# An attention and mixture-of-experts kernel on one core: GpSimd takes two of VectorE's last additions, and those additions, their scaling and the stores come in a new order

## The chip, the cores and the metric

The kernel runs on 1 core of a Trainium2 chip. The metric is the device time of one execution in microseconds (us). Beside the timed runs there is one profiled execution, whose trace gives every instruction's start and length.

## What is computed

The input is 2048 tokens of 256 numbers each. First comes a cross attention with a residual, then a mixture of 64 experts of which each token uses 8, again with a residual:

```
x = x + _L0_xattn_ref(_layernorm(x, axis=-1), ctx_2048, ctx_2048)
x = x + _L0_ffn_ref(_layernorm(x, axis=-1), router_weight, gate_proj, up_proj, down_proj)
...
h = silu(einsum('ecd,edi->eci', xe, gate_proj)) * einsum('ecd,edi->eci', xe, up_proj)
ye = einsum('eci,eid->ecd', h, down_proj)
contrib = where(valid[:, None], ye[se, posc], 0.0) * flat_w[order][:, None]
out = zeros((m, d), x.dtype).at[tok].add(contrib)
```

The last line matters here: each token's result is the sum of the outputs of its 8 experts, weighted, added to the token's row `x1`. Everything is float32.

## The kernel before

The tokens lie in 16 tiles of 128 rows. The first stage (`steps`) works through the tiles: attention, router, ranks, and a table of rows in memory. The second stage (`run`) works through the 64 experts: GpSimd gathers an expert's 128 rows, TensorE computes the expert, and the outputs go back to the tokens by three ways:

- Experts 0 to 13 ("hot") are given back by matmuls with 0/1 matrices during the second stage. VectorE adds these sums to `x1` (semaphore `comb_added`, which counts to 16 long before the end).
- Experts 14 to 61 are given back by GpSimd's indirect DMAs, which add rows into two tables in memory, `sums[0]` (even experts) and `sums[1]` (odd experts). `scattered[0]` and `scattered[1]` count them. `FIRST_DONE` is 0 and `LAST_DONE` is 1.
- Experts 62 and 63 are given back by TensorE at the very end: 6 matmuls for each tile, which land in PSUM (`late_ready` counts the tiles).

The end of the kernel joins these. The SyncE queue loads `sums[0]` in 8 pieces of two tiles (256 KB each) as soon as its last scatter has landed, then `sums[1]` in the same way, into `last[0]` and `last[1]` (a part of `wgu_sb`), 16 DMAs in a row. The pieces' semaphores are `last_loaded[n][c]`; the order listing calls them tok_loaded0 to 7 for the first table and tok_loaded8 to 15 for the second. Then the rows are added in 4 groups `g` of 4 tiles, by instructions of 128 x 1024 elements:

- `late_add(g)` adds the PSUM sums of experts 62 and 63 to `x1` (one operand in PSUM, one in SBUF), semaphore `late_added`.
- `first_add(g)` adds the first table's rows (both operands in SBUF), semaphore `last_half`.
- `last_add(g)` adds the second table's rows (both operands in SBUF). For groups 0 and 1 it is one instruction, and ScalarE scales the sum afterwards by each token's `p_toprec` (`scale_last(g)`, 4 instructions of 128 x 256, semaphore `last_scaled`). For groups 2 and 3 (`POST` is 2) ScalarE scales `x1` earlier (`scale_early(g)`, semaphore `early_scaled`, after `late_add(g)`), and `last_add(g)` is 4 instructions of 128 x 256, which scale the table's rows and add them, each after its tile's early scaling (semaphore `last_added`).

SyncE then stores `x1` in 8 pieces `c` of two tiles. In the kernel before, VectorE, ScalarE and SyncE each follow an order written out by hand at the end of their blocks. GpSimd's last instruction is its last scatter; it then waits for both tables' scatters and is done.

Of the kernel before, what the change touches and what calls it, by code (L numbers as in the profile page):

```python
# [10 lines left out]
TILES = TOKENS // P  # L11
# [17 lines left out]
WIDE = 4  # L29
WIDES = TILES // WIDE  # L30
POST = 2
# [27 lines left out]
ALU = mybir.AluOpType  # L59
# [4 lines left out]
def build(nc, tok, wgu, wd, wr, out):  # L64
# [6 lines left out]
    with ExitStack() as ctx:  # L71
# [3 lines left out]
        def sem(name):  # L75
            return ctx.enter_context(nc.semaphore(name))
# [176 lines left out]
        LAST = 8  # L253
        last_loaded = [tok_loaded[n * LAST:(n + 1) * LAST] for n in range(SUMS)]
        last_half = sem("last_half")
        last_summed, early_scaled, last_scaled = map(sem, ("last_summed", "early_scaled", "last_scaled"))
        last_added = sem("last_added")
        out_stored = sem("out_stored")
# [25 lines left out]
        @block.sync  # L284
        def _(sp):
            table_of = table[0:TOKENS, :].rearrange("(p t) d -> t p d", p=P)

            def load(t):
                sp.dma_start(tok_sb[:, t, :], tok[t * P:(t + 1) * P, :]).then_inc(tok_loaded[t], 16)

            def clear(n):
                sp.dma_start(sums[n].rearrange("(a p) d -> p a d", p=P),
                             zeros[:, 0:D].unsqueeze(1).broadcast_to([P, TOKENS // P + 1, D])
                             ).then_inc(zeros_stored, 16)

            def publish(t):

                sp.wait_ge(shares_ready, t + 1)
                sp.wait_ge(row_ready, t + 1)
                sp.dma_start(table_of[t], row[:, t % RING, :]).then_inc(row_stored[t % RING], 16)  # L300

            def weights(e, count, loaded):
                w = e % SLOTS
                sp.dma_start(wgu_sb[:, w:w + count, :], wgu[:, e:e + count, :]).then_inc(loaded, 16)
                sp.dma_start(wd_sb[:, w:w + count, :], wd[:, e:e + count, :]).then_inc(loaded, 16)

            for t in range(4):
                load(t)
            sp.dma_start(wr_sb[:, :, :], wr).then_inc(wr_loaded, 16)
            for t in range(4, FETCH):  # L310
                load(t)
            sp.wait_ge(zeros_set, 1)

            sp.dma_start(table[TOKENS:TOKENS + P, :], zeros[:, :]).then_inc(zeros_stored, 16)
            clear(0)

            for t in range(TILES):
                if t + FETCH < TILES:
                    load(t + FETCH)
                weights(t * GROUP, GROUP, weights_loaded)  # L320
                if t == FETCH:
                    clear(1)
                if t >= 1:
                    publish(t - 1)
            publish(TILES - 1)

            for j in range(LATES):

                sp.wait_ge(ye_ready, LATE_STEP * j + LATE)
                weights(EARLY + j * LATE, LATE, late_loaded[j])  # L330

            sp_last = [a[0:TOKENS, :].rearrange("(p t) d -> p t d", p=P) for a in sums]
            out_view = out_rows.rearrange("(t p) d -> p t d", p=P)
            w = TILES // LAST
            for n in (FIRST_DONE, LAST_DONE):

                sp.wait_ge(scattered[n], 16 * SCATTERS[n])
                for c in range(LAST):
                    sp.dma_start(last[n][:, c * w:(c + 1) * w, :], sp_last[n][:, c * w:(c + 1) * w, :]  # L339
                                 ).then_inc(last_loaded[n][c], 16)  # L340
            for c in range(LAST):
                if c < POST * WIDE // w:
                    sp.wait_ge(last_scaled, (c + 1) * w)
                else:
                    sp.wait_ge(last_added, (c + 1) * w - POST * WIDE)
                sp.dma_start(out_view[:, c * w:(c + 1) * w, :], x1[:, c * w:(c + 1) * w, :]).then_inc(out_stored, 16)
            sp.wait_ge(out_stored, 16 * LAST)

        @block.gpsimd
        def _(pool):  # L350
# [114 lines left out]
                scatter(e)  # L465
            for n in range(SUMS):
                pool.wait_ge(scattered[n], 16 * SCATTERS[n])

        @block.vector
        def _(dve):  # L470
# [221 lines left out]
            def late_add(g):  # L692

                t = g * WIDE
                dve.wait_ge(late_ready, t + WIDE)
                if g >= 1:
                    dve.wait_ge(last_half, g + 1)
                dve.tensor_tensor(x1[:, t:t + WIDE, :], late_wide(g), x1[:, t:t + WIDE, :], ALU.add
                                  ).then_inc(late_added, 1)

            def first_add(g):

                t, n = g * WIDE, FIRST_DONE
                for c in range(t // w, (t + WIDE) // w):
                    dve.wait_ge(last_loaded[n][c], 2 * 16)
                if g == 0:
                    dve.wait_ge(late_added, 1)
                dve.tensor_tensor(x1[:, t:t + WIDE, :], last[n][:, t:t + WIDE, :], x1[:, t:t + WIDE, :], ALU.add
                                  ).then_inc(last_half, 1)

            def last_add(g):

                t, n = g * WIDE, LAST_DONE
                for c in range(t // w, (t + WIDE) // w):
                    dve.wait_ge(last_loaded[n][c], 2 * 16)
                dve.wait_ge(last_half, g + 1)
                dve.wait_ge(late_added, g + 1)
                if g < POST:
                    dve.tensor_tensor(x1[:, t:t + WIDE, :], last[n][:, t:t + WIDE, :], x1[:, t:t + WIDE, :], ALU.add
                                      ).then_inc(last_summed, 1)  # L720
                else:
                    for u in range(t, t + WIDE):
                        dve.wait_ge(early_scaled, u - POST * WIDE + 1)
                        dve.scalar_tensor_tensor(x1[:, u, :], last[n][:, u, :], p_toprec[:, u:u + 1], x1[:, u, :],
                                                 ALU.mult, ALU.add).then_inc(last_added, 1)

            late_add(0)
            first_add(0)
            first_add(1)
            late_add(1)  # L730
            first_add(2)
            late_add(2)
            last_add(0)
            last_add(1)
            first_add(3)
            late_add(3)
            last_add(2)
            last_add(3)

        @block.scalar  # L740
        def _(act):
# [87 lines left out]
            def scale_early(g):  # L829

                act.wait_ge(late_added, g + 1)
                scale(g, early_scaled)

            def scale_last(g):

                act.wait_ge(last_summed, g + 1)
                scale(g, last_scaled)

            scale_early(2)
            scale_last(0)  # L840
            scale_last(1)
            scale_early(3)

# [253 lines left out]
```

## Time and profile before

| | us |
|---|---|
| median of 3 runs | 289.3 |
| lowest and highest run | 288.88 and 291.17 |
| the profiled execution's own time | 288.42 |
| its span, first to last instruction | 286.7 |
| VectorE busy | 183.0 |
| GpSimd busy | 194.5 |

The busy times are sums over the whole span. They do not tell what a change at the end is worth: the last 20 us have another pattern than the rest, and are read from the rows below. All times in rows count from the span's start.

### The profile page before, as it was taken

The numbers are of one execution on the slowest core, as the hardware profiler recorded it, in microseconds if no ns is written. First come the engines' busy times: TensorE is split into PE (matmuls) and PEld (weight loads), VectorE is DVE, ScalarE is ACT, GpSimd is POOL, SyncE is SP. The second block draws the span as 40 slices with busy tenths as digits, with TensorE's granted clock in tenths as the row PEclk, the third lists the DMA queues.
The fourth block names the chain that finished last, engine by engine and source line by source line (L and its number), as shares of the span: only waits on it lengthen the run. The fifth ranks groups of instructions, "written<-read, shape, count | busy, mean of one in ns | idle before, by whom it ended". The sixth has DMA issues, their size and how long they took to land.

```text
span 286.7 us, 6312 instructions
## 1 busy us (share of the span) xinstructions
PE 267.1 (93%) x1965; PEld 210.0 (73%) x1965; DVE 183.0 (64%) x550; ACT 144.6 (50%) x435; POOL 194.5 (68%) x259
## 2 busy tenths in 40 slices
PE   7999999999999899899999999999999999998930
PEld 3555665656566779789888888888888888895820
DVE  3789999999974389935643645643644542524595
ACT  2679898988851678633333323323323323333053
POOL 7676767767344777768778787778787878776000
PEclk9999999999999999999999999999999999999985
DMA  7999868985542488966787767776687545554978
GB/s 228 384 362 360 284 244 259 361 280 147 173 133 67 128 269 243 279 186 109 165 166 179 147 118 173 165 168 122 145 177 174 107 84 92 93 85 58 314 295 285
DMA packets 31776, 55.95 MB, mean 195 GB/s; under 512 B 3776, under 2 KB 18368, under 8 KB 31744
## 3 DMA queue, kind: packets, MB, share of 16 engines
q1 hardware_dynamic: 21952, 38.77, 41.2%
q0 software_dynamic: 9792, 16.78, 30.9%
q8 instruction: 16, 0.26, 0.4%
q14 instruction: 16, 0.13, 0.1%
HBM read 39.91 MB, written 15.63 MB: 194 GB/s over the span
## 4 chain that ended last, share of the span: by engine, by line
PE 56%; DVE 16%; DMA 8%; issue 8%; POOL 5%; ACT 4%; SPq 2%; DVEq 0%; ACTq 0%; POOLq 0%
PE ps L1030 24%; PE ps L998 12%; PE ps L1020 8%; DVE sbias L485 5%; PE ps L990 4%; POOL xe L435 3%; ACT probs L758 3%; DMA sum<-probs,index 3%; DVE slot_hot L582 2%; DMA wgu_sb<-sum 2%; PE ps L1007 2%; PE ps L909 2%; SPq L339 2%; DMA xe<-table,index 2%; DVE tok_sb L543 1%
## 5 line engine op out<-in xcount | busy, mean ns | idle before, releaser
L450 POOL DMA_INDIRECT sum<-probs,index x46 | 72.4, 1574 | 17.2 <-issue 12.6
L1030 PE MATMUL ps<-tok_sb,token_hot 128*128 128x256 bf16 x672 | 80.8, 272 | 0.0
L435 POOL DMA_INDIRECT xe<-table,index x64 | 63.6, 994 | 23.2 <-issue 15.2
L1030 PEld LDWEIGHTS ps<-tok_sb,token_hot 128*128 128x128 bf16 x672 | 65.5, 97 | 13.4
L801 ACT ACTIVATE xeT<-ps 128x256 f32<-128x256 f32 x64 | 24.4, 383 | 71.2 <-PE ps L990 71.2
L644 DVE COPY hT<-ps 96x128 f32<-96x128 f32 x64 | 18.4, 287 | 62.6 <-PE ps L1007 62.4
L998 PE MATMUL ps<-wgu_sb,xeT 128*128 128x192 f32 x256 | 52.3, 327 | 0.3 <-ACT xeT L801 0.3
L998 PEld LDWEIGHTS ps<-wgu_sb,xeT 128*128 128x128 f32 x256 | 40.2, 190 | 0.5 <-ACT xeT L801 0.5
L1020 PE MATMUL ps<-wd_sb,hT 96*128 96x256 f32 x128 | 38.2, 381 | 0.1
L758 ACT ACTIVATE probs<-ps,sbias 128x256 f32<-128x256 f32 x64 | 29.4, 471 | 6.1 <-DVE sbias L485 6.0
L674 DVE TENSOR_TENSOR token_hot<-within,ps 128x1792 bf16<-128x1792 f16 x16 | 32.1, 2007 | 0.0
L820 ACT ACTIVATE probs<-ps 128x256 f32<-128x256 f32 x48 | 18.4, 384 | 15.1 <-PE ps L1020 14.3
L990 PE MATMUL ps<-ident,xe 128*128 128x128 f32 x128 | 24.4, 273 | 0.2 <-DMA xe<-table,index 0.2
L806 ACT ACTIVATE sg<-ps 128x96 f32<-128x96 f32 x64 | 16.1, 251 | 16.0 <-PE ps L998 15.9
L650 DVE SCALAR_TENSOR_TENSOR h<-ps,xe,sg 128x96 f32<-128x96 f32 x64 | 19.5, 305 | 6.0 <-ACT sg L806 5.8
L854 PE MATMUL ps<-xn,tok_sb 64*128 64x256 f32 x128 | 21.9, 425 | 1.0 <-ACT xn L747 1.0
L1020 PEld LDWEIGHTS ps<-wd_sb,hT 96*128 96x128 f32 x128 | 19.4, 191 | 2.6 <-issue 0.2
L485 DVE TENSOR_REDUCE sbias<-ps 128x4 f32<-128x1024 f32 x16 | 19.5, 1217 | 2.5 <-PE ps L854 2.0
L356 POOL TENSOR_TENSOR rstd<-ve,neg_half 128x1 f32<-128x1 f32 x32 | 18.2, 567 | 2.7
L354 POOL TENSOR_SCALAR ve<-mv 128x1 f32<-128x1 f32 x32 | 6.2, 194 | 20.0 <-DVE mv L557 16.9
L1007 PE MATMUL ps<-ident,h 128*96 128x128 f32 x64 | 17.6, 275 | 1.7 <-DVE h L650 1.6
L990 PEld LDWEIGHTS ps<-ident,xe 128*128 128x128 f32 x128 | 16.3, 141 | 3.0 <-DMA xe<-table,index 1.0
(119 smaller groups left out, 403.9 us busy)
## 6 DMA issues: line engine op xcount, KB each, us to landing
wgu_sb<-in_wgu SPq DMA_DIRECT2D x32, 384.0 KB, 3.9
tok_sb<-in_tok SPq DMA_DIRECT2D x16, 384.0 KB, 5.7
wd_sb<-in_wd SPq DMA_DIRECT2D x32, 192.0 KB, 4.6
sum<-zeros SPq DMA_DIRECT2D x2, 2176.0 KB, 11.5
wgu_sb<-sum SPq DMA_DIRECT2D x16, 256.0 KB, 5.9
table<-row SPq DMA_DIRECT2D x16, 160.0 KB, 2.8
out_x<-tok_sb SPq DMA_DIRECT2D x8, 256.0 KB, 2.7
xe<-table,index POOLq DMA_INDIRECT x64, 3.5
```

The lines of the kernel that those rows point to most:

```text
L435: pool.indirect_dma_start(xe[:, r, :], None, table, bass.IndirectOffsetOnAxis(ap=index[:, e:e + 1], axis=0)).then_inc(gathered[r], 16)
L450: pool.indirect_dma_start(sums[n], rows, ye[:, k % YRING, :], None, compute_op=ALU.add).then_inc(scattered[n], 16)
L485: dve.reduce_max(sbias[:, a, :], scores_ps(a).rearrange("p b (c d) -> p (b c) d", c=DC), axis=AX.X, negate=True).then_inc(sbias_ready, 1)
L674: dve.tensor_tensor(token_hot[:, t % 2, :, :], within[:, :].unsqueeze(1).broadcast_to([P, HOT, P]), token_in(t % 2)[:, t, :].unsqueeze(2). ...
L758: act.activation(probs[:, a, n * D:(n + 1) * D], scores_ps(a)[:, n // DC, (n % DC) * D:(n % DC + 1) * D], ACT.Exp, bias=sbias[:, a, n:n + ...
L801: act.activation(xeT[:, a, :], xeT_ps(a), ACT.Copy).then_inc(xeT_copied, 1)
L854: mm = pe.matmul(scores_ps(a)[:, b, c * D:(c + 1) * D], tok_sb[rows, t, D + c * P:D + (c + 1) * P], xn[rows, a, :], start=True, stop=True)
L990: mm = pe.transpose(xeT_ps(a)[:, c * P:(c + 1) * P], xe[:, r, c * P:(c + 1) * P], ident[:, :])
L998: mm = pe.matmul(gu_ps(a), xeT[:, a, c * P:(c + 1) * P], wgu_sb[:, e % SLOTS, c * 2 * INNER:(c + 1) * 2 * INNER], start=(c == 0), stop=(c ...
L1007: pe.transpose(hT_ps, h[:, a, :], ident[:, :]).then_inc(hT_ready, 1)
L1020: pe.matmul(ye_ps(e), hT[:, a, :], wd_sb[:, e % SLOTS, :], start=True, stop=True).then_inc(ye_ready, 1)
L1030: mm = pe.matmul(comb_ps(t % 2), token_hot[:, t % 2, k // PARTS, :], ye_parts[:, k // PARTS, k % PARTS, :], start=(k == 0), stop=(k == HOT ...
```

## The change

GpSimd gets two instructions behind its last scatter: the first table's additions of groups 2 and 3 (tiles 8 to 15), which VectorE made before. They wait until the scatters of both tables have landed, for `comb_added`, and for the pieces that they read. VectorE's order is new, `late_add` now comes ahead of the first table's addition in every group, ScalarE scales group 0 ahead of group 2, and SyncE stores piece 4 ahead of piece 2 and piece 5 ahead of piece 3.

```
+        pool_added = sem("pool_added")
...
-            for c in range(LAST):
+            for c in (0, 1, 4, 2, 5, 3, 6, 7):
...
+            pool.wait_ge(comb_added, TILES)
+            for g in range(POST, WIDES):
+                t, n = g * WIDE, FIRST_DONE
+                for c in range(t * LAST // TILES, (t + WIDE) * LAST // TILES):
+                    pool.wait_ge(last_loaded[n][c], 2 * 16)
+                pool.tensor_tensor(x1[:, t:t + WIDE, :], last[n][:, t:t + WIDE, :], x1[:, t:t + WIDE, :], ALU.add
+                                   ).then_inc(pool_added, 1)
...
                 dve.wait_ge(late_ready, t + WIDE)
-                if g >= 1:
-                    dve.wait_ge(last_half, g + 1)
+                if g >= POST:
+                    dve.wait_ge(pool_added, g - POST + 1)
...
-                if g == 0:
-                    dve.wait_ge(late_added, 1)
+                dve.wait_ge(late_added, g + 1)
...
-                dve.wait_ge(last_half, g + 1)
+                dve.wait_ge(last_half, min(g + 1, POST))
...
             late_add(0)
             first_add(0)
+            late_add(1)
             first_add(1)
-            late_add(1)
-            first_add(2)
+            last_add(0)
             late_add(2)
-            last_add(0)
             last_add(1)
-            first_add(3)
+            last_add(2)
             late_add(3)
-            last_add(2)
             last_add(3)
...
+            scale_last(0)
             scale_early(2)
-            scale_last(0)
             scale_last(1)
             scale_early(3)
```

VectorE's last instructions in the kernel before, from its first addition of PSUM sums on. L698 is `late_add`, L708 `first_add`, L719 and L724 `last_add`:

```order
501 L698 TENSOR_TENSOR tok_sb<-ps,tok_sb 128x4x256 [waits late_ready]
502 L708 TENSOR_TENSOR tok_sb<-wgu_sb,tok_sb 128x4x256 [waits late_added,tok_loaded1,tok_loaded0]
503 L708 TENSOR_TENSOR tok_sb<-wgu_sb,tok_sb 128x4x256 [waits tok_loaded3,tok_loaded2]
504 L698 TENSOR_TENSOR tok_sb<-ps,tok_sb 128x4x256 [waits last_half,late_ready]
505 L708 TENSOR_TENSOR tok_sb<-wgu_sb,tok_sb 128x4x256 [waits tok_loaded5,tok_loaded4]
506 L698 TENSOR_TENSOR tok_sb<-ps,tok_sb 128x4x256 [waits last_half,late_ready]
507 L719 TENSOR_TENSOR tok_sb<-wgu_sb,tok_sb 128x4x256 [waits last_half,late_added,tok_loaded9,tok_loaded8]
508 L719 TENSOR_TENSOR tok_sb<-wgu_sb,tok_sb 128x4x256 [waits last_half,late_added,tok_loaded11,tok_loaded10]
509 L708 TENSOR_TENSOR tok_sb<-wgu_sb,tok_sb 128x4x256 [waits tok_loaded7,tok_loaded6]
510 L698 TENSOR_TENSOR tok_sb<-ps,tok_sb 128x4x256 [waits last_half,late_ready]
511 L724 SCALAR_TENSOR_TENSOR tok_sb<-wgu_sb,p_toprec,tok_sb 128x256 [waits late_added,last_half,early_scaled,tok_loaded13,tok_loaded12]
```

The same place on VectorE in the changed kernel, where L706 is `late_add`, L715 `first_add`, L726 and L731 `last_add`:

```order
501 L706 TENSOR_TENSOR tok_sb<-ps,tok_sb 128x4x256 [waits late_ready]
502 L715 TENSOR_TENSOR tok_sb<-wgu_sb,tok_sb 128x4x256 [waits late_added,tok_loaded1,tok_loaded0]
503 L706 TENSOR_TENSOR tok_sb<-ps,tok_sb 128x4x256 [waits late_ready]
504 L715 TENSOR_TENSOR tok_sb<-wgu_sb,tok_sb 128x4x256 [waits late_added,tok_loaded3,tok_loaded2]
505 L726 TENSOR_TENSOR tok_sb<-wgu_sb,tok_sb 128x4x256 [waits last_half,late_added,tok_loaded9,tok_loaded8]
506 L706 TENSOR_TENSOR tok_sb<-ps,tok_sb 128x4x256 [waits pool_added,late_ready]
507 L726 TENSOR_TENSOR tok_sb<-wgu_sb,tok_sb 128x4x256 [waits last_half,late_added,tok_loaded11,tok_loaded10]
508 L731 SCALAR_TENSOR_TENSOR tok_sb<-wgu_sb,p_toprec,tok_sb 128x256 [waits late_added,last_half,early_scaled,tok_loaded13,tok_loaded12]
509 L731 SCALAR_TENSOR_TENSOR tok_sb<-wgu_sb,p_toprec,tok_sb 128x256 [waits early_scaled] x3
510 L706 TENSOR_TENSOR tok_sb<-ps,tok_sb 128x4x256 [waits pool_added,late_ready]
511 L731 SCALAR_TENSOR_TENSOR tok_sb<-wgu_sb,p_toprec,tok_sb 128x256 [waits late_added,last_half,early_scaled,tok_loaded15,tok_loaded14]
```

Two additions are gone from the row. The last addition of PSUM sums now stands between the two groups of four scaled additions, and the first addition of the second table stands ahead of the third of PSUM sums.

The end of GpSimd's instructions in the changed kernel (the kernel before ends with the last scatter, L450, of the same form as L451 here):

```order
235 L451 DMA sum<-probs,index 2176x256 [waits scattered1,ye_copied]
236 L451 DMA sum<-probs,index 2176x256 [waits scattered0,ye_copied]
237 L451 DMA sum<-probs,index 2176x256 [waits scattered1,ye_copied]
238 L474 TENSOR_TENSOR tok_sb<-wgu_sb,tok_sb 128x4x256 [waits tok_loaded4,comb_added,tok_loaded5,scattered1,scattered0]
239 L474 TENSOR_TENSOR tok_sb<-wgu_sb,tok_sb 128x4x256 [waits tok_loaded7,tok_loaded6]
```

The two additions of the first table now stand here, behind all scatters.

## Rows read from the trace of the kernel before

**Rows 1.** The page's head, and its chain that ended last, by engine.

```profile
span 286.7 us, 6312 instructions
...
PE 56%; DVE 16%; DMA 8%; issue 8%; POOL 5%; ACT 4%; SPq 2%; DVEq 0%; ACTq 0%; POOLq 0%
```

**Rows 2.** The timeline from 262 us: start, length, engine, line, operation, [idle before].

```profile
262.88 1.55 POOL L450 DMA_INDIRECT sum<-probs,index  x1 [1.10 <-DMA sum<-probs,index]
...
264.04 8.40 SPq L339 DMA_DIRECT2D wgu_sb<-sum  x16
...
264.42 3.12 PE L1053 MATMUL ps<-tok_sb,slot_hot 128*128 128x256 bf16 x27 [0.19 <-DVE tok_sb L657]
266.92 1.22 DVE L698 TENSOR_TENSOR tok_sb<-ps,tok_sb 128x1024 f32<-128x1024 f32 x1 [2.56 <-PE ps L1053]
...
267.38 4.09 PE L1053 MATMUL ps<-tok_sb,row 128*128 128x256 bf16 x36
268.53 1.23 DVE L708 TENSOR_TENSOR tok_sb<-wgu_sb,tok_sb 128x1024 f32<-128x1024 f32 x1 [0.38 <-DMA wgu_sb<-sum]
270.83 1.23 DVE L708 TENSOR_TENSOR tok_sb<-wgu_sb,tok_sb 128x1024 f32<-128x1024 f32 x1 [1.08 <-DMA wgu_sb<-sum]
...
273.30 1.22 DVE L708 TENSOR_TENSOR tok_sb<-wgu_sb,tok_sb 128x1024 f32<-128x1024 f32 x1
...
274.62 1.22 DVE L698 TENSOR_TENSOR tok_sb<-ps,tok_sb 128x1024 f32<-128x1024 f32 x1
275.76 2.35 DVE L719 TENSOR_TENSOR tok_sb<-wgu_sb,tok_sb 128x1024 f32<-128x1024 f32 x2
275.88 6.49 ACT L827 ACTIVATE tok_sb<-tok_sb,p_toprec 128x256 f32<-128x256 f32 x16 [11.97 <-DVE tok_sb L698]
278.03 1.22 DVE L708 TENSOR_TENSOR tok_sb<-wgu_sb,tok_sb 128x1024 f32<-128x1024 f32 x1
278.41 5.73 SPq L346 DMA_DIRECT2D out_x<-tok_sb  x8
279.35 1.23 DVE L698 TENSOR_TENSOR tok_sb<-ps,tok_sb 128x1024 f32<-128x1024 f32 x1
280.49 3.25 DVE L724 SCALAR_TENSOR_TENSOR tok_sb<-wgu_sb,p_toprec,tok_sb 128x256 f32<-128x256 f32 x8
```

**Rows 3.** The chain that ended last, in order of time: start, length, what.

```profile
269.82 6.42 DMA wgu_sb<-sum
...
276.90 1.22 DVE tok_sb L719
```

**Rows 4.** Stretches: us, then PE, PEld, DVE, ACT, POOL busy; PEclk; DMA share; GB/s.

```profile
268.00:272.00 4.00, 4.00 (x39) 3.59 (x38) 2.54 (x3) 0.00 (x0) 0.00 (x0) 1.00 0.99 352
272.00:277.00 5.00, 2.75 (x26) 2.22 (x23) 4.79 (x6) 1.12 (x3) 0.00 (x0) 1.00 1.05 390
```

**Rows 5.** Line L346, the stores: from issue to landing.

```profile
DMA to landing us min/median/max: 2.2/2.7/2.9
```

**Rows 6.** GpSimd's additions and products, by line: ns min/median/max, starts, form.

```profile
L404 POOL TENSOR_TENSOR vT<-tok_sb,srec x16: 609/612/616, 11.8 to 79.6; 128x256 f32<-128x256 f32 x16
...
L419 POOL TENSOR_TENSOR earlier<-earlier,chosen x16: 299/303/308, 21.0 to 84.8; 128x64 f16<-128x64 f16 x16
```

**Rows 7.** Timeline pieces of the first stage, GpSimd and VectorE.

```profile
19.41 0.39 DVE L578 TENSOR_TENSOR expert_hot<-expert_no,dest_half 128x512 f16<-128x512 f16 x1
...
32.90 0.55 POOL L356 TENSOR_TENSOR rstd<-ve,neg_half 128x1 f32<-128x1 f32 x1
...
32.98 0.42 DVE L578 TENSOR_TENSOR expert_hot<-expert_no,dest_half 128x512 f16<-128x512 f16 x1
...
33.32 0.69 DVE L582 TENSOR_TENSOR slot_hot<-slot_no,dest_half 128x1024 f16<-128x1024 f16 x1
...
33.55 0.59 POOL L359 TENSOR_SCALAR shift<-mv,rstd 128x1 f32<-128x1 f32 x1
...
35.99 0.27 POOL L359 TENSOR_SCALAR shift<-mv,rstd 128x1 f32<-128x1 f32 x1
```

## The prediction

> **What bounds the kernel now.** The change touches only what comes behind the last scatter, so I read the page's head and chain [rows 1] for the size of the whole, and then the timeline of the last 25 us [rows 2]. The reader is to see four steps there. SyncE issues 16 loads from 264.04 on. Until about 277 us the DMA engines are the limit: their busy share is 0.99 and 1.05, at 352 and 390 GB/s [rows 4]. The chain of work that ended last says so too: the load issued at 269.82 lands at 276.24, and the second `last_add` waits for it until 276.90 together with VectorE's own queue [rows 3]. From 274.62 on VectorE never rests until its last scaled addition ends at 280.49 + 3.25 = 283.74; that is 9.1 us of back-to-back work [rows 2]. ScalarE's 16 scalings run beside it from 275.88 to 282.37. Then come the last store and the end, 286.7 - 283.74 = 2.96 us.
>
> When the pieces land matters for what follows. The first table's piece 3 lets VectorE start at 270.83 [rows 2], the second table's piece 3 lands at 276.24 [rows 3]; between them lie 8 pieces, so one lands every 5.4 / 8 = 0.68 us. The first table's piece 5 then lands at 272.2, its piece 7 at 273.5, the second table's piece 1 at 274.9, its piece 7 at 279.0.
>
> **What the change removes from VectorE.** Two `first_add`, one at 273.30 and one at 278.03, each 1.22 us long. Back to back one costs 1.14 us (two in 2.35 us, the second of which is 1.21); behind an instruction whose result it waits for, 1.32 us (273.30 to 274.62) [rows 2]. That is some 2.4 us off VectorE's 9.1 us, if it were all dense work.
>
> **What the new order makes of it.** I laid the new order out from the same durations, first as if GpSimd disturbed nothing. TensorE's group for tile 7 is done at 269.5: 30 of the matmuls end at 267.5, the next 36 come at (4.09 - 0.27) / 35 = 0.109 us, and 18 more are needed [rows 2]. So `late_add(1)` runs from 269.7 to 270.9 in what was idle time (1.08 us ahead of 270.83), and `first_add(1)`, which now waits for it, from 271.0 to 272.2. Then VectorE has nothing until the second table's piece 1 at 274.9: `last_add(0)` starts at 275.0. Behind it are `late_add(2)` and `last_add(1)`, so `last_add(2)` begins at 275.0 + 3 x 1.14 = 278.4. Its four instructions go at ScalarE's pace of 0.40 us (16 in 6.49 us), as do VectorE's own (8 in 3.25 us); ScalarE scales group 0 from 276.2 to 277.8 and has tile 8 scaled at 278.3, in time. `late_add(3)` then starts at 278.4 + 1.6 = 280.0 and ends at 281.2. Here is a link that the old order did not have: the last four additions need ScalarE's scaling of group 3, and that needs `late_add(3)`. ScalarE starts at 281.25, its first result is there 0.5 us later, and VectorE's four additions follow at 0.40 us: 281.8, 282.2, 282.6, 283.0, the last ends at 283.5. Before, it was 283.74. Of the 2.4 us that leave VectorE, some 2.2 us go back into the idle 272.2 to 275.0 and into the wait for ScalarE. The cover of the removed work was therefore the second table's loads, which bring nothing before 274.9 whatever VectorE has done.
>
> **The stores.** In the kernel before the last stores are 0.8 us apart and take 2.2 to 2.9 us to land [rows 5]. In the new order pieces 0 and 1 go out near 277 and 278, pieces 4, 2, 5, 3 between 279 and 281, and 6 and 7 at 282.7 and 283.5. The queue before the last one is shorter, so its landing may take 0 to 0.3 us less. I take 0.15. That sums to 283.5 - 283.74 - 0.15 = -0.4 us. SyncE waits for piece 4 with piece 2 behind it, and for 5 with 3 behind it; pieces 2 and 3 are ready at 280.3 and 281.1 by ScalarE, pieces 4 and 5 at 279.3 and 280.1 by VectorE, so nobody stands in the way.
>
> **GpSimd's two additions.** No row shows one of 128 x 1024. Nearest is the product of 128 x 256 float32 at 0.612 us; four of it are 2.45 us, the upper bound. Against the 64-element one at 0.303 us the slope is 0.309 / 192 = 1.61 ns an element, which gives 0.612 + 768 x 0.00161 = 1.85 us, the lower bound [rows 6]. I take 2.2, between them and on the side of the float32 row. The engine waits for nothing but the pieces: the scatters are the ones that release the second table's loads, and `comb_added` is long done. Its first addition starts at piece 5, at 272.3, and ends at 274.5; the second is ready then (piece 7 at 273.5) and ends at 276.7. VectorE wants them at 276.1 (`late_add(2)` needs the first) and 280.0 (`late_add(3)` needs the second). As waits, then, they cost nothing, with 1.6 and 3.3 us of cover. Nothing is queued on GpSimd behind them.
>
> **What they cost as company.** The first stage shows what GpSimd and VectorE do to each other. GpSimd's small L359 takes 0.27 us at 35.99 beside VectorE instructions that read PSUM or one operand. At 33.55, when VectorE runs L582 with two SBUF operands until 34.01, the same instruction takes 0.59 us and ends 0.13 us after VectorE's [rows 7]. So an instruction of GpSimd that reads SBUF does not pass one of VectorE with two SBUF operands; it waits until that is over. `first_add` and `last_add` are of that kind on VectorE, `late_add` is not (one operand in PSUM). The other way round the rows give only a short case: VectorE's L578 at 32.98 begins inside GpSimd's L356 (32.90 to 33.45) and takes 0.42 instead of the 0.39 of 19.41 [rows 7], so it is not held until GpSimd's instruction ends. But L356 reads one element per row and spends the rest computing, while an addition of 1024 elements reads until near its end. I take it that VectorE waits for such an addition as GpSimd waited for VectorE's.
>
> The Trainium skill ("SBUF — State Buffer", section "Who interferes with whom") has a rule for this: a VectorE instruction with two SBUF inputs and a GpSimd instruction that reads SBUF exclude each other, and the one that starts first holds the port for its whole length. The row at 33.55 agrees; the row at 32.98 does not agree with "whole length" (0.03 us of waiting, where the rule would give 0.47). By the rule the time would be my forecast's, by the row at 32.98 that of the first rival. The skill's "GPSIMD Engine Reference" (section 3.1) gives 4497 ns for an addition of 2048 elements; half of it, an estimate, is 2.25 us, and with it the sum below would be 0.1 us higher.
>
> With exclusion, who comes first decides. GpSimd's second addition starts at 274.5, VectorE's `last_add(0)` is ready at 275.0: GpSimd is first by 0.5 us, and VectorE waits until 276.8, 1.8 us. All of the chain behind it moves by that, since from 275.0 on it has no slack: ScalarE's parts hang on VectorE's, and the loads are in by 279.0, ahead of their use at 283.6. Nor does the shift win anything back. **The sum**: -0.4 + 1.8 = +1.4 us, a span of 288.1 and a profiled execution of 288.42 + 1.4 = 289.8. The median of the runs was 289.3, 0.9 above the profiled one, so I forecast 289.3 + 1.4 = 290.7. With 1.85 us for an addition VectorE waits until 276.1 and the sum is +0.7; with 2.45 it waits until 277.3 and it is +1.9. So this case alone spans 290.0 to 291.2.
>
> **Rivals.** (1) *No disturbance*, or one so short that it does not count, as at 32.98. Then the sum is -0.4 (-0.25 to -0.55) us: 288.9. For it speaks that row, against it that long additions read all the time.
>
> (2) *VectorE goes first always*, even into a running addition, which then stands still. GpSimd's second addition has done 0.5 us when `last_add(0)` comes, 1.1 more during `late_add(2)`, then `last_add(1)` and the four scaled additions hold it up until 280.1; it ends at 280.7. `late_add(3)`, which waits for it, is 0.7 us late: -0.4 + 0.7 = +0.3, 289.6. For it speaks that GpSimd is the one seen waiting.
>
> (3) *GpSimd's additions are longer than any bound of mine*, and VectorE waits for both. From 2.7 us on, `last_add(0)` slips in between the two, and the second addition then stands in front of `last_add(1)`. At 3.5 us: first addition to 275.8, `last_add(0)` to 277.1, second addition to 280.6, `last_add(1)` at 280.6 instead of 277.3, 3.4 us late: -0.4 + 3.4 = +3.0, 292.3, over 1% slower. Against it stand both bounds. The point from which it is over 1% is an addition of 3.4 us.
>
> (4) *GpSimd's end.* After its last instruction (262.88 + 1.55) and the landing of the scatters near 268, no row tells what GpSimd still does until 286.7. Were there closing work of over 10 us, it would now end after the stores. I can't price it; it would be slower.
>
> **Chances.** What a measurement of this kernel can tell from no change is about 1%, 2.9 us. Forecast 0.50, rival (1) 0.22, rival (2) 0.11, rival (3) 0.07, rival (4) 0.05, and 0.05 for all else. The range from 288.6 to 291.9 holds the first three with the bounds of the addition and of the stores, and leaves rivals (3) and (4) out. Faster by over 1% needs 2.9 us, which the loads do not allow before 274.9 and the ScalarE link not after: 0.03. Slower by over 1%: rivals (3), (4) at their far ends and a little of the rest, 0.10. Within 1%: 0.87.
>
> **What the profile would show.** VectorE idle from 272.2 to about 275, then `last_add(0)` starting late or lasting much longer than 1.22 us, until some 276.8 plus its own length; GpSimd's L474 twice at 1.85 to 2.45 us, from 272.3, without a gap; ScalarE idle before its last four scalings; the last scaled addition of VectorE ending near 285.3 and the span at 288.1. If `last_add(0)` runs at 275.0 in 1.22 us, rival (1) or (2) is right, and L474's second length tells which (2.2 or some 6 us). The forecast fails if the pieces land in another rhythm: a second table 0.5 us earlier would put VectorE ahead of GpSimd's second addition.

## The result, and the profile after

| | before | changed |
|---|---|---|
| median of 6 runs | 289.23 us | 290.86 us |
| lowest and highest | 288.84 and 291.17 | 289.89 and 293.25 |
| profiled execution | 288.42 | 289.89 |
| its span | 286.7 | 288.1 |

The ratio is 1.0064, with a 95% interval of 1.0034 to 1.0093: the changed kernel is a little slower, within the 1% that was forecast. The forecast was 290.7 us and a span of 288.1. Of the runs in the experiments below, one of the twelve of "late 1 ahead, again" was in the core's slower state; it counts in that kernel's median and not in its ratio.

The timeline of the changed kernel's end answers to [rows 2] (start, length, engine, line, operation, [idle before]). L706 is `late_add`, L715 `first_add`, L726 and L731 `last_add`, L474 GpSimd's additions, L832 ScalarE's scalings.

```profile
264.87 8.12 SPq L340 DMA_DIRECT2D wgu_sb<-sum  x16
...
269.98 1.23 DVE L715 TENSOR_TENSOR tok_sb<-wgu_sb,tok_sb 128x1024 f32<-128x1024 f32 x1 [1.85 <-DMA wgu_sb<-sum]
271.12 1.22 DVE L706 TENSOR_TENSOR tok_sb<-ps,tok_sb 128x1024 f32<-128x1024 f32 x1
...
272.48 1.23 DVE L715 TENSOR_TENSOR tok_sb<-wgu_sb,tok_sb 128x1024 f32<-128x1024 f32 x1
...
272.94 2.96 POOL L474 TENSOR_TENSOR tok_sb<-wgu_sb,tok_sb 128x1024 f32<-128x1024 f32 x1 [7.65 <-DMA wgu_sb<-sum]
...
275.46 1.52 DVE L726 TENSOR_TENSOR tok_sb<-wgu_sb,tok_sb 128x1024 f32<-128x1024 f32 x1 [1.76 <-DMA wgu_sb<-sum]
275.86 3.33 POOL L474 TENSOR_TENSOR tok_sb<-wgu_sb,tok_sb 128x1024 f32<-128x1024 f32 x1
276.90 1.21 DVE L706 TENSOR_TENSOR tok_sb<-ps,tok_sb 128x1024 f32<-128x1024 f32 x1
277.02 5.00 ACT L832 ACTIVATE tok_sb<-tok_sb,p_toprec 128x256 f32<-128x256 f32 x12 [13.12 <-DVE tok_sb L726]
277.95 7.79 SPq L347 DMA_DIRECT2D out_x<-tok_sb  x8
278.04 2.24 DVE L726 TENSOR_TENSOR tok_sb<-wgu_sb,tok_sb 128x1024 f32<-128x1024 f32 x1
280.20 1.66 DVE L731 SCALAR_TENSOR_TENSOR tok_sb<-wgu_sb,p_toprec,tok_sb 128x256 f32<-128x256 f32 x4
281.78 1.21 DVE L706 TENSOR_TENSOR tok_sb<-ps,tok_sb 128x1024 f32<-128x1024 f32 x1
283.03 1.71 ACT L832 ACTIVATE tok_sb<-tok_sb,p_toprec 128x256 f32<-128x256 f32 x4 [1.01 <-DVE tok_sb L706]
283.67 1.67 DVE L731 SCALAR_TENSOR_TENSOR tok_sb<-wgu_sb,p_toprec,tok_sb 128x256 f32<-128x256 f32 x4 [0.68 <-ACT tok_sb L832]
```

The reader is to look at four lengths. Every 128 x 1024 addition of VectorE took 1.22 or 1.23 us before. Here L706, with an operand in PSUM, still does. The two L726, with both operands in SBUF, take 1.52 and 2.24 us, and GpSimd's two additions 2.96 and 3.33. Set the four against each other:

- GpSimd's first begins at 272.94, VectorE's L715 ends at 272.48 + 1.23 = 273.71, GpSimd's ends at 275.90: 2.2 us after 273.71.
- VectorE's first L726 begins at 275.46 and ends at 276.98, 1.08 us after GpSimd's first is over at 275.90; without a wait it would have ended at 276.68, 0.3 us earlier.
- GpSimd's second ends at 279.19, 2.2 us after VectorE's 276.98. VectorE's L706, which runs in between, does not hold it.
- VectorE's second L726 ends at 280.28, 1.09 us after 279.19: a wait of 1.0 us.

So each engine's two-operand instruction lets the other's pass, one after another, four times in a row. VectorE loses 0.3 + 1.0 = 1.3 us. Its last scaled addition ends at 283.67 + 1.67 = 285.34, and from there to the span's end it is 2.8 us (2.96 before). The idle 1.76 us ahead of 275.46 and the 0.68 us ahead of the last four stand nowhere in the kernel before; together they are the 2.4 us that were removed.

The whole end also starts later here than in the profile before: SyncE's loads begin at 264.87 instead of 264.04, and the second table's pieces follow. The chain that ended last shows it (start, length, what; [rows 3] has the like of before):

```profile
263.74 5.52 DMA sum<-probs,index
...
269.63 5.75 DMA wgu_sb<-sum
...
275.46 1.53 DVE tok_sb L726
...
281.86 1.15 DVE tok_sb L706
...
283.03 0.52 ACT tok_sb L832
```

The second table's piece 1 lands at 269.63 + 5.75 = 275.4, against the 274.9 worked out for before. From piece to end it is 12.7 us here and 286.7 - 274.9 = 11.8 before, so 0.9 us belong to the end itself and 0.5 to its later start in this one execution. The 274.9 is worked out from the spacing of the pieces and not seen landing, so this division is an estimate.

### The profile page after: what moved, and what is told of

The parts are those of the page before. It is cut to its first block, busy times and chain, and to the rows that moved or that the text cites. A ratio compares the mean times of both kernels' runs of the same rounds, so it can differ in the third digit from the quotient of the medians.

```text
span 288.1 us, 6310 instructions
## 1 busy us (share of the span) xinstructions
PE 267.9 (93%) x1965; PEld 210.3 (73%) x1965; DVE 182.7 (63%) x548; ACT 144.5 (50%) x435; POOL 200.2 (69%) x261
## 4 chain that ended last, share of the span: by engine, by line
PE 60%; DVE 17%; DMA 7%; issue 7%; POOL 4%; ACT 4%; DVEq 0%; SPq 0%; ACTq 0%; POOLq 0%
PE ps L1035 25%; PE ps L1003 12%; PE ps L1025 8%; DVE sbias L493 5%; PE ps L995 4%; DMA sum<-probs,index 3%; POOL xe L436 3%; DVE slot_hot L590 3%; PE ps L1012 2%; ACT probs L763 2%; DMA wgu_sb<-sum 2%; PE ps L929 2%; PE ps L914 2%; DMA xe<-table,index 2%; DVE tok_sb L551 2%
## 5 line engine op out<-in xcount | busy, mean ns | idle before, releaser
L451 POOL DMA_INDIRECT sum<-probs,index x46 | 72.4, 1574 | 18.3 <-issue 11.4
L825 ACT ACTIVATE probs<-ps 128x256 f32<-128x256 f32 x48 | 18.4, 383 | 15.2 <-PE ps L1025 14.3
L357 POOL TENSOR_TENSOR rstd<-ve,neg_half 128x1 f32<-128x1 f32 x32 | 17.6, 551 | 2.7
```

The source lines that it names most:

```text
L451: pool.indirect_dma_start(sums[n], rows, ye[:, k % YRING, :], None, compute_op=ALU.add).then_inc(scattered[n], 16)
```

## The experiments

Three theories. **A**: GpSimd's additions and VectorE's two-operand additions shut each other out. **B**: the new order costs, above all `late_add(3)` between the two groups of scaled additions. **C**: the changed kernel's scatters land later. Ratios are to the kernel before, run on the same chip in the same session, with 95% intervals; times are medians of the runs in us. The first four rows shared a chip, so did the next four, and so did the three after them; the last row stands by itself, and so does the first comparison (1.0064). Each kernel ran twelve times, but "one tile at a time" six times and "late end of GpSimd" four times.

| kernel | time | ratio | interval |
|---|---|---|---|
| order alone | 288.59 | 0.9975 | 0.9956 to 0.9994 |
| short additions | 289.48 | 1.0006 | 0.9987 to 1.0026 |
| one tile at a time | 291.08 | 1.0066 | 1.0041 to 1.0092 |
| no wait for late 3 | 289.79 | 1.0025 | 1.0001 to 1.0048 |
| changed kernel again | 290.21 | 1.0046 | 1.0021 to 1.0071 |
| late 1 ahead | 288.35 | 0.9966 | 0.9940 to 0.9991 |
| GpSimd alone | 289.88 | 1.0026 | 0.9998 to 1.0053 |
| write only | 288.75 | 0.9991 | 0.9960 to 1.0022 |
| late end of GpSimd | 293.45 | 1.017 | 1.0125 to 1.0215 |
| one addition on GpSimd | 288.86 | 1.0005 | 0.9978 to 1.0032 |
| late 1 ahead, again | 288.36 | 0.9990 | 0.9963 to 1.0016 |
| order alone, again | 288.26 | 0.9967 | 0.9937 to 0.9997 |

**Order alone.** The edit, against the changed kernel:

```
-            pool.wait_ge(comb_added, TILES)
-            for g in range(POST, WIDES):
-                ...
-                pool.tensor_tensor(x1[:, t:t + WIDE, :], last[n][:, t:t + WIDE, :], x1[:, t:t + WIDE, :], ALU.add)
...
             first_add(1)
+            first_add(2)
+            first_add(3)
             last_add(0)
```

> The changed kernel with GpSimd's two additions given back to VectorE, which makes them as its fifth and sixth large addition (groups 2 and 3 of the first table, between first_add(1) and last_add(0)); the rest of the new order, ScalarE's and SyncE's, stays. Theory A (GpSimd's additions and VectorE's additions of two SBUF operands shut each other out, 1.3 us of VectorE waiting in the changed kernel's trace): both additions fit VectorE's idle time before the second table's pieces land; last_add(0) starts when its piece lands, at most 0.3 us later; no addition takes over 1.25 us; the time is about 288.9 to 289.3, nearly 2 us under the changed kernel. Theory B (the new order is to blame, with late_add(3) between the scaled additions and ScalarE's scaling of group 3 behind it): the time stays near the changed kernel's, 290.5 or more. Theory C (the scatters land 0.8 us later because of the change's longer GpSimd program): here they land as before, and half of the difference is gone whatever VectorE does: 290.0.

The ratio is 0.9975: 0.9% under the changed kernel's 1.0064, and 0.25% under the kernel before. In the profile, L709 is `first_add`, L720 `last_add` and L699 `late_add`:

```profile
273.26 3.50 DVE L709 TENSOR_TENSOR tok_sb<-wgu_sb,tok_sb 128x1024 f32<-128x1024 f32 x3
276.68 1.22 DVE L720 TENSOR_TENSOR tok_sb<-wgu_sb,tok_sb 128x1024 f32<-128x1024 f32 x1
277.81 1.22 DVE L699 TENSOR_TENSOR tok_sb<-ps,tok_sb 128x1024 f32<-128x1024 f32 x1
...
278.95 1.22 DVE L720 TENSOR_TENSOR tok_sb<-wgu_sb,tok_sb 128x1024 f32<-128x1024 f32 x1
```

VectorE makes all three remaining additions of the first table in one run of 3.50 us, and goes over into the second table's without idle time; L720 is back at 1.22 us. Taken back from GpSimd, the two additions fit into VectorE's idle time here. `late_add(3)` still stands between the scaled additions, and VectorE still waits 0.67 us for ScalarE's scaling of group 3. That rules out theory B. The repetition:

> The order-alone kernel once more, since the kernel with late_add(1) ahead gave 0.9966 at first and 0.9990 at its repetition. Theory A: 0.9965 to 1.0000 again, 0.6 to 0.9% under the changed kernel; VectorE's additions all at 1.25 us or less. Should it come out at 1.003 or more, the first run's gain was chance and the new order is not shown to be harmless.

It gave 0.9967. The order by itself is thus a small gain, shown twice.

**Short additions.** GpSimd adds only the first number of each row, 4 numbers per partition instead of 1024, and the rest of these rows is left out:

```
-                pool.tensor_tensor(x1[:, t:t + WIDE, :], last[n][:, t:t + WIDE, :], x1[:, t:t + WIDE, :], ALU.add
+                pool.tensor_tensor(x1[:, t:t + WIDE, 0:1], last[n][:, t:t + WIDE, 0:1], x1[:, t:t + WIDE, 0:1], ALU.add
```

> The changed kernel with GpSimd's two additions cut to the first number of each row (4 instead of 1024 elements per partition); the first table's rows of tiles 8 to 15 are left out but for that. Every wait, semaphore and order stays. Theory A: the additions take some 0.2 us each, VectorE's last_add(0) and last_add(1) take 1.22 us, and the time falls to the sum without disturbance, 288.9 (-0.4 against the kernel before), or 289.4 if the pieces land as late as in the changed kernel's profile. Theory B: 290.5 or more, as the order is the same. Theory C: 290.0 or more, as GpSimd's program is as long.

1.0006, which is 0.6% or 1.7 us under the changed kernel (1.0064), with every wait and every order the same. GpSimd's additions take 0.21 us each in its profile, and both L726 1.22 us. The size of the additions is what costs. The two intervals, 0.9987 to 1.0026 here and 0.9956 to 0.9994 for the order alone, overlap a little. The medians on the same chip differ by 0.9 us (289.48 and 288.59), and why stays open.

**Write only.** Each of GpSimd's additions is replaced by two fills of the same size (L476), and the rows that it would have added are left out:

```
+            pool.wait_ge(h_ready, EXPERTS)
...
-                pool.tensor_tensor(x1[:, t:t + WIDE, :], last[n][:, t:t + WIDE, :], x1[:, t:t + WIDE, :], ALU.add
-                                   ).then_inc(pool_added, 1)
+                for k in (t - POST * WIDE, t - POST * WIDE + 2 * WIDE):
+                    one = pool.memset(xe[:, k:k + WIDE, 0:D], 0.0)
+                one.then_inc(pool_added, 1)
```

> The changed kernel with each of GpSimd's two additions replaced by two fills of 128 x 1024 numbers in a buffer that nobody reads any more, so that GpSimd writes SBUF for about as long (some 2.2 us a group) and reads none of it. The first table's rows of tiles 8 to 15 are left out. Theory A as a conflict over reading: last_add(0) and last_add(1) take 1.22 us, and the time is that of the short-additions kernel, 1.000. Theory A as a conflict over reading or writing alike: they wait as in the changed kernel, 1.006.

0.9991, beside 1.0046 for the changed kernel on the same chip:

> The changed kernel once more, as a control for the other three. Theory A, B and C alike: 0.4 to 0.9% slower than the kernel before, as at first (1.0064); a VectorE addition of the second table, last_add(0) or last_add(1), longer than 1.22 us in its profile; GpSimd's two additions 2.2 us each and as much more as VectorE's two-operand additions stand in front of them.

In the write-only timeline the four fills run without a gap from 273.07 to 276.70. They lie beside VectorE's L717 (272.82 to 274.05) and beside the first L728 (275.72 to 276.94), both with two SBUF operands, and both keep their length:

```profile
272.82 1.23 DVE L717 TENSOR_TENSOR tok_sb<-wgu_sb,tok_sb 128x1024 f32<-128x1024 f32 x1
...
273.07 3.63 POOL L476 MEMSET xe<- 128x1024 f32 x4 [7.49 <-DMA wgu_sb<-sum]
...
275.72 1.22 DVE L728 TENSOR_TENSOR tok_sb<-wgu_sb,tok_sb 128x1024 f32<-128x1024 f32 x1 [1.67 <-DMA wgu_sb<-sum]
...
278.00 1.21 DVE L728 TENSOR_TENSOR tok_sb<-wgu_sb,tok_sb 128x1024 f32<-128x1024 f32 x1
```

GpSimd isn't slowed either: all four fills took 0.95 us, those beside VectorE's additions and those beside nothing. The fills end before the second L728, so that one tells nothing. They also go to another buffer (`xe`) than the additions' `x1`; a fill of `x1` itself was not tried. In the changed kernel the overlap with `first_add(1)` cost GpSimd's reading addition some 0.6 us (2.96 against 2.35 undisturbed, below).

The changed kernel's repetition has the same pattern as its first profile: GpSimd's first addition waits for VectorE's `first_add(1)`, `last_add(0)` is 0.15 us too long, `last_add(1)` 1.0 us.

```profile
272.69 1.23 DVE L715 TENSOR_TENSOR tok_sb<-wgu_sb,tok_sb 128x1024 f32<-128x1024 f32 x1
...
273.25 2.87 POOL L474 TENSOR_TENSOR tok_sb<-wgu_sb,tok_sb 128x1024 f32<-128x1024 f32 x1 [9.03 <-DMA wgu_sb<-sum]
...
275.83 1.37 DVE L726 TENSOR_TENSOR tok_sb<-wgu_sb,tok_sb 128x1024 f32<-128x1024 f32 x1 [1.91 <-DMA wgu_sb<-sum]
...
278.26 2.23 DVE L726 TENSOR_TENSOR tok_sb<-wgu_sb,tok_sb 128x1024 f32<-128x1024 f32 x1
```

**GpSimd alone.** The changed kernel, but VectorE, ScalarE and SyncE in the order of before:

```
             late_add(0)
             first_add(0)
-            late_add(1)
             first_add(1)
-            last_add(0)
+            late_add(1)
             late_add(2)
+            last_add(0)
             last_add(1)
-            last_add(2)
             late_add(3)
+            last_add(2)
             last_add(3)
```

> GpSimd's two additions alone: VectorE's, ScalarE's and SyncE's orders are those of the kernel before, without the two additions that GpSimd makes. Theory A: the first lies over VectorE's late_add(1) (one operand in PSUM, no wait), late_add(2) waits for it until 274.6, where it started before, and the second holds last_add(0) up by 0.9 us, which the two removed additions more than pay: the last scaled addition at 283.4, 289.0 to 289.6, ratio 0.998 to 1.002. Theory B (the order costs, GpSimd does not): VectorE has 2.3 us less to do in the old order, 287.5 or less. Theory C (a longer GpSimd program delays the scatters): 1.002 or more.

The ratio of 1.0026 and the median of 289.88 us lie just above theory A's figures (1.002 and 289.6) and far from theory B's 287.5. Theory C had named 1.002 or more, so this ratio alone does not part A from C. In the profiled execution the loads start at 263.15, earlier than the 264.04 of before, and the time is 288.58, 1.3 us under the median; what the slower executions lose is not shown. The profiled one has the case that the prediction described, GpSimd first. L729 is `last_add(0)`:

```profile
274.03 2.35 POOL L474 TENSOR_TENSOR tok_sb<-wgu_sb,tok_sb 128x1024 f32<-128x1024 f32 x1
274.18 1.22 DVE L708 TENSOR_TENSOR tok_sb<-ps,tok_sb 128x1024 f32<-128x1024 f32 x1 [1.38 <-POOL tok_sb L474]
275.32 2.14 DVE L729 TENSOR_TENSOR tok_sb<-wgu_sb,tok_sb 128x1024 f32<-128x1024 f32 x1
```

In it, GpSimd's addition, undisturbed, takes 2.35 us and ends at 276.38; VectorE's ends at 277.46, 1.08 us later, and is 0.92 us too long. L708 runs beside it at 1.22.

**One tile at a time.** Eight additions of 256 in place of two of 1024:

```
+                for u in range(t, t + WIDE):
+                    pool.tensor_tensor(x1[:, u, :], last[n][:, u, :], x1[:, u, :], ALU.add).then_inc(pool_added, 1)
```

> The changed kernel with GpSimd's two additions of 1024 elements cut into eight of 256, one tile each. Theory A, if the port goes from one instruction to the next waiting one: VectorE waits at most some 0.6 us each time, GpSimd is held up instead, and late_add(3) may wait for the eighth addition; the time is 289.6 to 290.3. Theory A, if GpSimd's eight instructions hold it as one: as the changed kernel, 290.9. Theory B: 290.9 too. The single addition should take about 0.61 us, as the product of 256 elements does.

1.0066, as slow as the changed kernel. The time is what "held as one" gave, but the profile does not show it held as one. VectorE's two L726 hardly wait now, and GpSimd does:

```profile
271.45 8.23 POOL L475 TENSOR_TENSOR tok_sb<-wgu_sb,tok_sb 128x256 f32<-128x256 f32 x8 [7.75 <-DMA wgu_sb<-sum]
274.66 1.23 DVE L726 TENSOR_TENSOR tok_sb<-wgu_sb,tok_sb 128x1024 f32<-128x1024 f32 x1 [2.53 <-DMA wgu_sb<-sum]
...
276.93 1.30 DVE L726 TENSOR_TENSOR tok_sb<-wgu_sb,tok_sb 128x1024 f32<-128x1024 f32 x1
278.16 2.60 DVE L731 SCALAR_TENSOR_TENSOR tok_sb<-wgu_sb,p_toprec,tok_sb 128x256 f32<-128x256 f32 x4
```

The turn did change hands between GpSimd's eight instructions. But the scaled additions (L731) also have two SBUF operands, and four of them take 2.60 us instead of 1.66; and one addition of 256 takes 0.72 us by the fastest of the eight, so that eight are 5.7 us where two of 1024 are 4.7 (two in 4.66 us in the kernel with GpSimd alone). GpSimd ends at 279.68. In SyncE's waits in the same profile (what it waited for: us in total, times, longest) the exit, L71, waits 0.8 us for something other than the stores; before and in the changed kernel that wait is 0.2 us.

```profile
SPq L71 <- DMA out_x<-tok_sb: 2.0, 1, 2.0
SPq L71 <- PEq L71: 0.8, 1, 0.8
```

The same line in the kernel before:

```profile
SPq L71 <- PEq L71: 0.2, 1, 0.2
```

The next experiment takes this up. The profiled execution took 289.43 us, the fastest of the six and 1.65 under their median, so how the median's time comes about is read from a faster one.

**Late end of GpSimd.** The order-alone kernel, with this behind GpSimd's last scatters:

```
+            pool.wait_ge(last_added, WIDE + 1)
+            pool.memset(zeros[:, 0:1], 0.0)
```

> The order-alone kernel, with one fill of a single number per partition by GpSimd at its end, which waits for VectorE's fifth scaled addition, near 284. It tests rival (4), the closing work of GpSimd: in the per-tile kernel the span ended 8.0 us after GpSimd's last instruction, and the kernel's exit then waited 0.8 us for something other than the stores. If closing takes that long after GpSimd's last instruction whatever it was, the span ends near 284.3 + 8.0 = 292.3, and the time is 1.2 to 1.6% over before. If GpSimd's closing is short, the time is that of the order-alone kernel, 0.9975.

The ratio is 1.017, a shade over the 1.2 to 1.6% that were expected, with a span of 292.1. GpSimd's row of its timeline:

```profile
284.03 0.10 POOL L470 MEMSET zeros<- 128x1 f32 x1 [19.17 <-DVE tok_sb L727]
```

And SyncE's last waits:

```profile
SPq L71 <- PEq L71: 4.7, 1, 4.7
...
SPq L71 <- DMA out_x<-tok_sb: 1.8, 1, 1.8
```

From GpSimd's end at 284.13 to the span's end it is 8.0 us, and in the per-tile kernel 287.7 - 279.7 = 8.0 too. The stores were in 4.7 us before the exit. So in this program GpSimd's last instruction must end 8 us before the program would otherwise end, or it sets the end. In the changed kernel's profile it ended at 279.19, 8.9 us before the end: 0.9 us to spare. In the kernel before it ended at 264.43, 22.3 us before the end: 14.3 us to spare. Whether the 0.9 us run out in the changed kernel's slower executions is not shown.

**No wait for late 3.** VectorE makes all additions, and ScalarE never makes it wait. Against the kernel before:

```
-            for c in range(LAST):
+            for c in (0, 1, 4, 5, 2, 3, 6, 7):
...
             late_add(0)
             first_add(0)
+            late_add(1)
             first_add(1)
-            late_add(1)
             first_add(2)
             late_add(2)
+            first_add(3)
             last_add(0)
+            late_add(3)
             last_add(1)
-            first_add(3)
-            late_add(3)
             last_add(2)
             last_add(3)
...
             scale_early(2)
             scale_last(0)
+            scale_early(3)
             scale_last(1)
-            scale_early(3)
```

> VectorE makes all additions, in the order late 0, first 0, late 1, first 1, first 2, late 2, first 3, last 0, late 3, last 1, last 2, last 3, so that ScalarE can scale group 3 ahead of group 1 and never makes VectorE wait; the stores go 0, 1, 4, 5, 2, 3, 6, 7. Worked out from the durations of the kernel before: the last scaled addition ends 1.2 us earlier, at 282.5, and the time is 288.1. Theory A and theory B both expect that; theory B expects it to be some 2 us under the order-alone kernel, theory A some 0.8.

This missed: 1.0025 instead of 0.996. The timeline shows the eight scaled additions in one run, without a wait for ScalarE, as worked out, but they end 1.2 us later than the 282.5 that were expected, and more is lost behind them:

```profile
279.22 5.64 SPq L347 DMA_DIRECT2D out_x<-tok_sb  x8
...
280.43 3.25 DVE L725 SCALAR_TENSOR_TENSOR tok_sb<-wgu_sb,p_toprec,tok_sb 128x256 f32<-128x256 f32 x8
```

VectorE's first addition of a table row started at 269.80 in this profile and at 268.53 in the one before, from which the 282.5 was worked out; that is 1.3 us. VectorE is done at 283.68, 1.7 us ahead of the changed kernel, but the span is 287.7: 4.0 us from there to the end instead of 2.8 to 3.0. The first store goes out at 279.22, and all eight are issued by 284.86, in 5.6 us instead of the changed kernel's 7.8. SyncE's last issue ends 1.2 us after VectorE's last addition, and the last wait for the stores is 2.5 us instead of 2.0:

```profile
SPq L71 <- DMA out_x<-tok_sb: 2.5, 1, 2.5
```

So a part of the wait has moved into the stores, which now come closer together. That is read from one profile; no experiment isolates it.

**Late 1 ahead.** A single move in the kernel before, with the waits that go with it:

```
+            late_add(1)
             first_add(1)
-            late_add(1)
             first_add(2)
```

> The kernel before with a single move: late_add(1) stands ahead of first_add(1), in VectorE's idle time before the first table's next pieces. GpSimd adds nothing, ScalarE's and SyncE's orders are those of before. Everything behind moves up by some 0.75 us (the last scaled addition at 283.0 instead of 283.74), and the stores stay evenly spaced: 288.4, 0.997 of before. Theory B in the form that the new order as such costs time expects no gain, 289.1 or more. It also tells whether the order-alone kernel's 0.9975 came from this one move.

0.9966, and the repetition

> The kernel with late_add(1) ahead once more, as the control for the kernel with one addition on GpSimd: 0.9966 within 0.0025.

0.9990. Together a gain of some 0.2%, of which the repetition by itself shows nothing. The order-alone kernel's gain is the better supported one.

**One addition on GpSimd.** The same kernel (`late_add(1)` ahead), with `first_add(3)` on GpSimd:

```
-            first_add(3)
...
+                pool.tensor_tensor(x1[:, t:t + WIDE, :], last[n][:, t:t + WIDE, :], x1[:, t:t + WIDE, :], ALU.add
+                                   ).then_inc(pool_added, 1)
```

> The kernel with late_add(1) ahead, with one addition alone on GpSimd: the first table's rows of group 3. Theory A (1.14 us less on VectorE, against up to 1.0 us in which last_add(0) waits for GpSimd's reading, which itself first waits for first_add(2)): 0.995 to 0.998, no better than the same kernel without GpSimd (0.9966) by more than 0.3 us. If the port conflict is not what eats the gain, the whole 1.14 us shows: 0.993.

The ratio is 1.0005, beside 0.9990 without GpSimd's addition on the same chip; the intervals overlap, so the timed runs show no gain and no clear loss. VectorE has an addition less, and gets a wait for it (L729 is `last_add(0)`):

```profile
274.00 2.35 POOL L474 TENSOR_TENSOR tok_sb<-wgu_sb,tok_sb 128x1024 f32<-128x1024 f32 x1 [9.94 <-DMA wgu_sb<-sum]
...
275.24 2.19 DVE L729 TENSOR_TENSOR tok_sb<-wgu_sb,tok_sb 128x1024 f32<-128x1024 f32 x1
```

2.19 instead of 1.22 us: 0.97 us of waiting against 1.14 saved. The ratio is above the 0.995 to 0.998 that were expected, and the kernel without GpSimd that this was worked out from had itself come out at 0.9966 then and at 0.9990 now.

**Theory C** has no support as the main cause. It expected 290.0 us for the order alone and 290.0 or more for the short additions; measured were 288.59 and 289.48, the latter with as many instructions on GpSimd as in the changed kernel. The start of the 16 loads differs by more from profile to profile than by kernel. SyncE's first load began between 263.15 and 265.34 in the eight profiles with something on GpSimd behind its scatters, 264.3 in the mean, and between 262.55 and 265.97 in the six without, 263.9 in the mean. A delay of some tenths of a microsecond is not excluded.

## Why the prediction was right, and where it was not

**The idle time that swallows the removed work.** Right. VectorE stood idle for 1.76 us ahead of the second table's first piece (2.8 were forecast; the first table came later than in the profile before, and `first_add(1)` ended at 273.71 instead of 272.2), and ScalarE's scaling of group 3 held up the last four additions as laid out: `late_add(3)` ends at 282.99, ScalarE starts at 283.03, VectorE at 283.67.

**The sum without disturbance, -0.4 us.** Not shown, and not clearly contradicted. Short additions and write only gave 1.0006 and 0.9991, in the mean no difference, with some 0.5 us of uncertainty (worked out from the two intervals); the forecast ratio of 0.9986 lies just outside the first interval (from 0.9987) and within the second.

**GpSimd's addition, 2.2 us.** It took 2.35 us undisturbed, inside the bounds of 1.85 and 2.45. But the slope under the lower bound, 1.61 ns an element, was too flat: between an addition of 256 (0.72 us at the shortest, where the product of 256 took 0.61) and one of 1024 it is 2.1 ns. The profile was to show 1.85 to 2.45 us twice; it shows 2.96 and 3.33, because each of the two waited for VectorE as well.

**The exclusion.** Right in kind: each engine waited for the other, whichever was second, until the other's instruction was over. The short case at 32.98 [rows 7] doesn't carry over to a long addition: `last_add(0)` waited 0.92 us (GpSimd alone) and 0.97 us (one addition on GpSimd). By the Trainium skill ("SBUF — State Buffer", "Who interferes with whom") whoever issues first has the shared ports for the whole instruction; these two waits agree. The same section says that a VectorE instruction with two SBUF inputs contends with a GpSimd instruction that reads SBUF and not with one that only writes it. The fills beside L717 and L728 agree: the two took 1.23 and 1.22 us.

**Who comes first.** This step failed. The prediction put it so: "GpSimd's second addition starts at 274.5, VectorE's `last_add(0)` is ready at 275.0: GpSimd is first by 0.5 us, and VectorE waits until 276.8, 1.8 us." In both profiles of the changed kernel it is otherwise. The race that decides is an earlier one, which the prediction passed over with 0.1 us between its own numbers: `first_add(1)` ending at 272.2 against GpSimd's start at 272.3. VectorE was in first (272.48 against 272.94), GpSimd's first addition ended at 275.90 instead of 274.5, so that `last_add(0)` came between GpSimd's two additions and the second stood before `last_add(1)`, in the manner of rival (3), though for another reason than a longer addition. (In that rival's sum, 280.6 is 3.3 us after 277.3 and not 3.4; nothing hangs on it.) VectorE waited 0.3 + 1.0 = 1.3 us in place of 1.8.

**The total.** +1.4 us was forecast; measured were +0.64% and +0.46%, 1.9 and 1.3 us. The profiled span met 288.1 to the tenth, but by luck, as two errors cancel: 0.5 us less waiting, 0.5 us of later loads in that execution. The forecast's own sum with the waiting that was seen, -0.4 + 1.3, is +0.9 us, somewhat under both measured differences. What GpSimd's long reading additions cost is best read from the timed runs: 1.0064 against 1.0006, from two sessions, and 1.0046 against 0.9991, on one chip, 1.7 and 1.6 us. The profile accounts for 1.3 us of it as waiting; the rest is within the uncertainty of the runs and stays open.

**Rival (4)** was given a chance of 0.05 and no price. GpSimd's closing is real, 8.0 us, and missed the changed kernel's end by 0.9 us in its profile. The prediction gave it 10 us of room, for a GpSimd that ends at 276.7; it ended at 279.19.

**The stores** behaved as laid out, 2.8 us from VectorE's end instead of 2.96.

## What to carry to other kernels

Before giving GpSimd a VectorE instruction with both operands in SBUF, look at what VectorE does in those microseconds: if it too reads two SBUF operands, the work isn't shared but queued, at GpSimd's 2.35 us in place of VectorE's 1.22. Find out first whether the engine that is to be relieved has idle time of its own in front of the next wait; here 2.3 us of additions fitted into it, and the new order alone was worth 0.3%. And where the time from GpSimd's last instruction to the end is short, look at it: in this program, work on GpSimd in the last 8 us sets the end.

## What had not been expected

GpSimd needs 8.0 us from the end of its last instruction to the end of the program, in two kernels, whether that instruction was the last of eight additions or a fill of one number (292.1 - 284.13 and 287.7 - 279.7). No instruction of GpSimd stands in the timeline in that time; it appears only as a longer last wait of the exit, 0.8 and 4.7 us instead of 0.2.

An addition on GpSimd that is cut into four takes 0.5 us longer (0.72 x 4 = 2.9 against 2.35 us), and VectorE's short scaled additions pay for the finer turns: four took 2.60 us instead of 1.66.
